# Ternary weights kept as signs, the binarised weight in one step, a division on GpSimd, and new engine orders

### What is the reference?

```python
# layer 1: 16 heads, softmax over 128 keys
attn = jax.nn.softmax(scores, axis=-1)
# layer 2f
alpha = jnp.mean(jnp.abs(w), axis=1, keepdims=True)
bw = jnp.where(w >= 0, 1.0, -1.0) * alpha          # returned as (bw - w) + w
out = jnp.einsum('bsi,oi->bso', x, bw) + bias
# layer 3f
abs_mean = jnp.maximum(jnp.mean(jnp.abs(w)), 1e-5)
q = jnp.where(w > 0.7 * abs_mean, 1, jnp.where(w < -0.7 * abs_mean, -1, 0))
ternary = w + (q * abs_mean - w)
h = jnp.square(jax.nn.relu(jnp.einsum('bsd,hd->bsh', x, ternary(w_fc))))   # 640 wide
out = jnp.einsum('bsh,dh->bsd', h, ternary(w_proj))
```

### What does the change do?

The ternary weights are left as signs (-1, 0, 1), which drops two of four VectorE instructions for each; the product of the two means is held in `late` and is multiplied in where the last product is added to x. The binarised weight is written in one step, without subtracting and adding w. The division of layer 1's softmax rows moves from VectorE to GpSimd, behind a semaphore of its own. All four orders and WARM are set anew.

```diff
+        late = sb("late", 1)[:, :]
+        latent_inverse = sem_each("latent_inverse")
 # GpSimd
+                elif name == "1 p":
+                    g = of[1]
+                    for a in range(2):
+                        pool.wait_ge(latent_inverse[s], 2 * g + a + 1)
+                        part = heads(rows_of(s, "1", g)[:, a * 512:(a + 1) * 512], 4)
+                        own = slice(g * GROUP + a * 4, g * GROUP + a * 4 + 4)
+                        G.tensor_tensor(part, part, spread(inverse[s][:, own], P), ALU.mult).then_inc(rows_divided[s], 1)
 # VectorE, "prep sums"
+                    now(V.tensor_scalar(late, scale[:, 0:1], scale[:, 0:1], None, ALU.mult))
+                    V.tensor_scalar(late, late, scale[:, 1:2], None, ALU.mult)
 # VectorE, "prep 3" (once for each of the two weights)
                     now(V.tensor_scalar(tmp, w, ternary[:, 4 + i:5 + i], None, ALU.is_lt))
-                    now(V.scalar_tensor_tensor(out=tmp, in0=w, scalar=ternary[:, 2 + i:3 + i], in1=tmp, op0=ALU.is_gt, op1=ALU.subtract))
-                    now(V.scalar_tensor_tensor(out=tmp, in0=tmp, scalar=ternary[:, i:i + 1], in1=w, op0=ALU.mult, op1=ALU.subtract))
-                    V.tensor_tensor(w, w, tmp, ALU.add).then_inc(w3f_ready, 1)
+                    V.scalar_tensor_tensor(out=w, in0=w, scalar=ternary[:, 2 + i:3 + i], in1=tmp, op0=ALU.is_gt, op1=ALU.subtract).then_inc(w3f_ready, 1)
 # VectorE, "prep 2"
-                        ins = V.tensor_scalar(tmp[:, own], tmp[:, own], -1.0, alpha[:, b:b + 1], ALU.add, ALU.mult)
-                    now(ins)
-                    now(V.tensor_tensor(tmp, tmp, w, ALU.subtract))
-                    V.tensor_tensor(w, tmp, w, ALU.add).then_inc(w2f_ready, 1)
+                        ins = V.tensor_scalar(w[:, own], tmp[:, own], -1.0, alpha[:, b:b + 1], ALU.add, ALU.mult)
+                    ins.then_inc(w2f_ready, 1)
 # VectorE, "1 p"
                         now(V.tensor_reduce(sums[s][:, own], part, X_AXIS, ALU.add))
-                        now(V.reciprocal(inverse[s][:, own], sums[s][:, own]))
-                        V.tensor_tensor(part, part, spread(inverse[s][:, own], P), ALU.mult).then_inc(rows_divided[s], 1)
+                        V.reciprocal(inverse[s][:, own], sums[s][:, own]).then_inc(latent_inverse[s], 1)
 # VectorE, "store"
-                    update(s, "3f out")
+                    bank = filled(vec, "3f out", s)
+                    V.scalar_tensor_tensor(out=x[s][:, :], in0=bank[:, 0:WIDTH], scalar=late, in1=x[s][:, :], op0=ALU.mult, op1=ALU.add)\
+                        .then_inc(emptied("3f out", s), 1)
 # WARM, first entries (61 products before in all, 68 after)
-WARM = {('0 zT', 0): 11, ('0 ref', 0): 1, ('0 ref rows', 0): 2, ('0 k', 0): 1, ...
+WARM = {('0 zT', 0): 17, ('0 ref', 0): 7, ('0 k', 0): 2, ('0 ref rows', 0): 1, ('0 v', 1): 1, ('prep sel',): 1, ...
 # DVE_ORDER, where the second "prep 3" and "prep 2" stand
-    ... ('1f ask', 0), ('1f z', 0), ('prep sums',), ('prep 3', 0), ('1f rows', 0), ... ('1f rows', 1), ('prep 2',), ...
-    ... ('1f router', 1), ('prep 3', 1), ('1f route', 1), ('2 ask', 0), ...
+    ... ('1 k', 1), ('0f pick', 1), ('prep sums',), ... ('1 s', 1, 0), ('prep 2',), ('1 s', 1, 1), ...
+    ... ('1f ask', 0), ('1f z', 0), ('prep 3', 0), ('prep 3', 1), ('1f rows', 0), ... ('1f router', 1), ('1f route', 1), ...
 # PE_ORDER, the start
-    ('0 zT', 0), ('0 ref', 0), ('0 sup', 0), ('0 ref rows', 0), ('0 k', 0), ('0 q', 0), ('0 sup', 1), ('0 s', 0),
+    ('0 zT', 0), ('0 ref', 0), ('0 sup', 0), ('0 k', 0), ('0 q', 0), ('0 sup', 1), ('0 s', 0), ('0 ref rows', 0),
```

More of the change, by code:

```diff
@@ L112 @@
     ('0 s', 1, 0), ('0 s', 1, 1), ('0 ao', 0, 0), ('0f ask', 0), ('0f z', 0), ('0f zT', 0), ('0 ao', 1, 0),
[8 rows of a table removed]
[8 rows of a table added]
     ('1f gate', 1, 1), ('2 s', 0, 0), ('2 av', 0, 0), ('2f ask', 0), ('2f z', 0), ('2 ask', 1), ('2 z', 1),
[4 rows of a table removed]
[4 rows of a table added]
 ]
 ACT_ORDER = [
[17 rows of a table removed]
[18 rows of a table added]
 ]
 POOL_ORDER = [
-    ('0 ask', 0), ('0 ask', 1), ('prep sel',), ('masks', 1), ('0 z', 0), ('0 ref rows', 0), ('0 z', 1), ('0f ask', 0),
-    ('0 ref rows', 1), ('0f ask', 1), ('1 ask', 0), ('masks', 0), ('1 ask', 1), ('1f ask', 0), ('1f ask', 1),
[4 rows of a table removed]
[7 rows of a table added]
 ]
@@ L179, in jobs @@
     return out
-WARM = {('0 zT', 0): 11, ('0 ref', 0): 1, ('0 ref rows', 0): 2, ('0 k', 0): 1, ('0f sel', 0): 1, ('0f onehot', 1): 1,
[4 rows of a table removed]
+WARM = {('0 zT', 0): 17, ('0 ref', 0): 7, ('0 k', 0): 2, ('0 ref rows', 0): 1, ('0 v', 1): 1, ('prep sel',): 1,
[4 rows of a table added]
 class Ring:
```

### Where does the old version spend its time?

How to read it: one execution, slowest core, us unless ns; L and a number is a source line. 1 busy time by engine, 2 the same in 40 slices (tenths; PEclk the granted TensorE clock), 3 DMA queues, 4 the chain that set the end, 5 groups by cost and what they waited for, 6 DMA issues and landing times.

```text
span 197.7 us, 3838 instructions; the slowest of 8 cores (193.9 to 197.7 us)
## 1 busy us (share of the span) xinstructions
PE 176.1 (89%) x1328; PEld 137.6 (70%) x1328; DVE 135.0 (68%) x551; ACT 85.7 (43%) x209; POOL 53.4 (27%) x88
## 2 busy tenths in 40 slices
PE   7399999997899997999897889899798989998794
PEld 7299877975469785757686645485686756676683
DVE  0214978898768999898878275799555878585331
ACT  0323457834454969553181612351402363674130
POOL 3110295208200000100625502001022488873100
PEclk9958999999999999999999999999999999999999
DMA  6872899999820000000000000000000000000001
GB/s 139 168 250 44 257 255 361 354 327 341 345 103 3 0 2 0 0 3 0 0 3 2 2 0 0 3 0 0 0 0 3 2 0 3 0 5 0 0 3 53
DMA packets 5747, 14.99 MB, mean 76 GB/s; under 512 B 2528, under 2 KB 4192, under 8 KB 5216
## 3 DMA queue, kind: packets, MB, share of 16 engines
q1 hardware_dynamic: 5440, 14.33, 24.0%
q10 hardware_dynamic: 288, 0.41, 0.6%
HBM read 14.48 MB, written 0.26 MB: 75 GB/s over the span
## 4 chain that ended last, share of the span: by engine, by line
PE 54%; DVE 22%; issue 7%; ACT 6%; POOL 5%; DMA 4%; SPq 0%; POOLq 0%; DVEq 0%; ACTq 0%
PE general_psum L1019 11%; PE general_psum L1034 7%; PE general_psum L1026 6%; DMA w<-in_w 4%; PE score_psum L1034 4%; PE score_psum L1156 4%; PE general_psum L1296 4%; PE score_psum L1280 3%; DVE prob_rows L754 3%; POOL prob_rows L505 3%; PE general_psum L1232 3%; PE score_psum L1055 2%; PE general_psum L1041 2%; DVE big L975 2%; PE score_psum L1101 1%
## 5 line engine op out<-in xcount | busy, mean ns | idle before, releaser
L452 POOL TENSOR_TENSOR rstd<-var_eps,minus_half 128x1 f32<-128x1 f32 (+1 forms) x18 | 10.6, 591 | 101.4 <-DVE var_eps L715 101.4
L505 POOL TENSOR_TENSOR prob_rows<-prob_rows,peak 128x512 f32<-128x512 f32 x24 | 24.3, 1039 | 11.9 <-DVE peak L754 11.9
L1019 PE MATMUL general_psum<-const,prob_rows 128*128 128x128 f32 x194 | 26.4, 275 | 0.9 <-POOL prob_rows L505 0.4
L1019 PEld LDWEIGHTS general_psum<-const,prob_rows 128*128 128x128 f32 x194 | 21.7, 141 | 5.8 <-issue 5.1
L754 DVE CUSTOM_DVE_ANT_0 prob_rows<-score_psum,mask 128x128 f32<-128x128 f32 x98 | 21.5, 285 | 3.8 <-PE general_psum L1019 2.4
L609 ACT ACTIVATE probs<-general_psum 128x512 f32<-128x512 f32 x32 | 17.7, 597 | 9.3 <-PE general_psum L1019 9.2
L1041 PE MATMUL general_psum<-ones 128*128 128x128 f32 x106 | 18.8, 317 | 1.7 <-POOL ones L438 1.0
L1041 PEld LDWEIGHTS general_psum<-ones 128*128 128x128 f32 x106 | 16.6, 228 | 4.1 <-issue 2.0
L527 ACT ACTIVATE zT<-general_psum 128x256 f32<-128x256 f32 x20 | 7.7, 383 | 21.1 <-PE general_psum L1019 19.1
L1034 PE MATMUL score_psum<-wm,zT 128*128 128x512 f32 x32 | 14.5, 595 | 0.0
L527 ACT ACTIVATE big<-general_psum 128x512 f32<-128x512 f32 x16 | 8.9, 591 | 7.6 <-PE general_psum L1019 7.4
(11 more groups left out here) (228 smaller groups left out, 370.8 us busy)
## 6 DMA issues: line engine op xcount, KB each, us to landing
wm<-in_wm SPq DMA_DIRECT2D x1, 3072.0 KB, 28.4
w1o<-in_w1o SPq DMA_DIRECT2D x1, 2560.0 KB, 17.1
w1q<-in_w1q SPq DMA_DIRECT2D x1, 1280.0 KB, 15.7
w3f<-in_w3f SPq DMA_DIRECT2D x1, 1280.0 KB, 15.9
w1f<-in_w1f SPq DMA_DIRECT2D x1, 840.0 KB, 19.1
w<-in_w SPq DMA_DIRECT2D x1, 832.0 KB, 28.0
w<-in_w SPq DMA_DIRECT2D x1, 768.0 KB, 10.4
rows<-in_rows SPq DMA_DIRECT2D x1, 652.0 KB, 9.5
```

Of the source, the lines that this page charges most:

```text
L452: G.tensor_tensor(rstd[s][:, 0:n], var_eps[s][:, 0:n], minus_half[:, 0:n], ALU.pow).then_inc(power_out[s], 1)
L505: G.tensor_tensor(part, part, spread(top[:, a * 4:a * 4 + 4], P), ALU.subtract).then_inc(rows_lowered[s], 1)
L1019: ins = T.transpose(bank[:, b * P:b * P + P], source[:, b * P:b * P + P], ident)
```

### How fast was the old version?

| what | value |
|---|---|
| time, median of 3 runs | 199.35 us (199.02 to 199.45) |
| the profiled execution's own time | 199.58 us |
| its span on the slowest core (core 5) | 197.7 us |
| spans of the 8 cores | 193.9 to 197.7 us |
| PE busy | 176.1 us (89%) |
| DVE busy | 135.0 us (68%) |
| ACT busy | 85.7 us (43%) |
| POOL busy | 53.4 us (27%) |
| chain that ended last | PE 54%, DVE 22%, issue 7%, ACT 6%, POOL 5%, DMA 4% |
| warm-up products, L1041, into the general banks | 106 instructions, two to a product, mean 317 ns |
| "prep 3" for the second weight, on the chain | 126.49 to 131.99 us |

### What was expected?

TensorE was taken to bound the kernel; 199.35 - 2.5 (clock) - 1.2 (ternary weight) - 0.2 (division) + 0.1 (scaling) = 195.55, rounded up to 195.8 us for later starts of some cores. Range 193.4 to 198.2 us.

### What happened to the run time?

The kernel now needs 2.9% less time.

The changed kernel takes 193.61 us (median of 4 runs, 193.46 to 198.07) against 199.4 us: the ratio is 0.9707, with a 95% interval of 0.9683 to 0.9731. That is 5.8 us less. In the run of 198.07 us one core had a mean clock of 0.983; the ratio and its interval leave that run out. The execution of the profile took 193.49 us.

The account below looks back on a forecast made before the run.

Parts of the forecast that it names:

- the two largest terms of the sum: The clock at the start, about 2.5 us, and the second ternary weight leaving the chain, 1.2 us.
- TensorE bounds the kernel, so VectorE's time returns only where TensorE idles: Whole kernel: TensorE is busy 176.1 of 197.7 us, so removed VectorE time counts only where TensorE idles.
- The low clock at the start: Around the first transposes: 12 more products of ones keep the clock up on every core, gaining about 2.5 us.
- that returns most of the 3.8 us: Keeping the clock up at the start returns most of the span difference between core 5 (197.7) and core 4 (193.9).
- 0.8 us by which the added products of ones delay the first useful one: At the start: the longer queue of products of ones delays the first useful product by about 0.8 us.
- The second ternary weight leaves the chain: At 126.5 us, where it stood for 5.5 us: counted as 1.2 us gained, since TensorE had other work beneath.
- The division: Layer 1: moving 5.5 us to GpSimd delays the last transposes some 0.4 us a half; 0.2 us net gain.
- The scaling at the end: At the kernel's end: multiplying the scale in there costs 0.1 us.
- The way to the other side: One core's clock still falls after a delayed first product, and new orders add waits: 200.5 us; chance of slower 0.10.

### Why the time came out inside the range, and 2.2 us below the point

The forecast was 195.8 us with a range from 193.4 us on, the time is 193.61 us: inside, by 0.2 us, and partly by luck, since the two largest terms of the sum were too large and the largest gain had no term. The main cause of the gain is the pair of new orders and freed VectorE time, not either alone. With the longer warm-up, the shorter arithmetic and the division on GpSimd, but in the old orders, the kernel took 197.76 us, and the median of the eight cores' spans was 194.55 us; the new orders, with the later warm-up products that were set along with them, take this to 193.61 us and 191.3 us. With VectorE's old work put back under the new orders, four of its cores spanned 201.4 to 203.2 us (the other four, at a granted clock of 0.81 to the end, are left out).

The traces show where the time went. Three products cut a core's span into stretches: layer 0's first scores, the second product with layer 1's output weight (w_out), and the first with the expert weights. Each stretch takes nearly the same on most cores of a kernel (but for the last row), so the median over the cores says it (us):

| kernel | first scores to second w_out | to first experts | to the end |
|---|---|---|---|
| before | 70.2 | 26.4 | 82.7 |
| old orders, all else of the change but the later warm-up | 70.1 | 26.4 | 82.4 |
| changed | 69.9 | 24.75 | 80.8 |
| changed, with layer 3's old order | 69.9 | 24.75 | 81.75 |
| changed, with the division back on VectorE | 72.5 | 24.9 | 80.8 |
| changed, with all of VectorE's work back (four cores) | 74.3 | 31.4 | 80.8 |

**TensorE bounds the kernel, so VectorE's time returns only where TensorE idles: right.** In the old orders the shorter arithmetic took 7.1 us of busy time from VectorE and 0.05 us from the median core (195.05 to 195.0 us), and the division's move 0.45 us.

**The low clock at the start, 2.5 us: the mechanism right, the term mis-sized.** Before, TensorE idled for 2.2 us until the first weights came, and on core 5 the granted clock then read 0.50 (1.2 GHz) from 10 to 15 us; in the profiled execution after the change it reads 1.00 (2.4 GHz) on all cores. With the old warm-up put back at the start of the changed kernel the time is 195.37 us, 1.8 us more. But the longer warm-up alone in the kernel before gave no difference that can be told (ratio 0.9966, 0.9914 to 1.0019): the median core gained 0.7 us (1.4 us by the mean over the runs that the ratio uses), the slowest ended at 196.9 instead of 197.7 us. The step that was too large is "that returns most of the 3.8 us": it took the whole distance between the slow and the fast cores as the clock's. With the clock mended at the start, a core whose loads came late took the place of the one with the low clock. In the profiled execution TensorE waited 1.4 us there for the load of one weight, and an exponential came 0.6 us after its input, behind sums over another late weight in ScalarE's line. In five of the ten runs of that kernel the slowest core still had a mean clock of 0.991 or less. One trace of such a core (same warm-up, with the shorter arithmetic) has both in one place: TensorE waited 1.69 us for the late load, and behind it the clock read 0.66 over 25 to 30 us. The other part of this term, 0.8 us by which the added products of ones delay the first useful one, isn't seen on the slowest core after: it waits 0.57 us for its first rows with those products done.

**The second ternary weight leaves the chain, 1.2 us: wrong in size where it stood.** The chain of waits had it for 5.5 us at 126.5 us, yet making it short there, together with all the other arithmetic, was worth 0.05 us on the median core and 0.3 us between the first expert product and the end, since TensorE had two large expert products to do beneath it.

**The division, 0.2 us net: small in the old orders (0.45 us), not in the new ones.** With the division alone put back on VectorE in the changed kernel, the median core rose by 2.5 us, to 193.8 us.

**The scaling at the end, 0.1 us: right.** VectorE's last two instructions take 484 ns each instead of about 420 ns.

**The new orders: no term at all. This is the step that is missing.** The prediction read the diff's order lists only for where the ternary weights went. Together with the later warm-up products, which were not taken apart from them, they gave 3.25 us on the median core. Nearly all of it lies behind the second w_out product: 0.9 us is layer 3's order (81.75 against 80.8 us above; put back alone it moved the median core to 191.9 us), and 2.3 us come between that w_out product and layer 3's last scores. Which moves in there earn them was not tested. The gain ahead of that point is 0.2 us. Two moves there can be named: they take the product and the exponential off the places behind the late loads. With only those moves made in the old orders, with the longer warm-up, all cores of the profiled execution ended within 1.0 us, though 1.05 us later in the median, since 2.75 us of sums now stood ahead of the second stream's copy. The spread shrank with the change but didn't go: the slowest core was 2.65 us above the median in the one profile without the new orders and 0.65 to 1.5 us in its three other runs, and 0.4, 0.75, 1.1 and 5.2 us in the four runs with them.

**The way to the other side, a clock that still falls on one core: it exists, but didn't set the result.** One of the four runs of the changed kernel took 198.07 us, with core 1 at a mean clock of 0.983 and a span of 196.3 us; at which point of that run the clock fell isn't known, as it has no trace. The time of 200.5 us named for this case wasn't reached.

### What carries over to other kernels?

A row of the chain of waits gives the length of a piece of work, not its worth. Before counting on it, ask what the bound engine does in that time; here 5.5 us on the chain were worth at most 0.3 us until the orders were set anew around them. Orders that are tuned for freed time depend on it: take the change and the reordering as one thing, and test the parts from both ends, since the same VectorE work gave 0.5 us when it was taken out of the old orders and cost 10.6 us when it was put back into the new ones. When the slowest core sets the time, look at each core's reason for being late: in the kernel before, the low clock at the start was the slowest core's, and with it mended a late load was, through its wait and at times through a clock that fell behind it. Mending the first alone gave no difference that could be told in the time.

A kernel whose cores run the same program can be read by stretches between products of the bound engine. In the kernel before, the two stretches behind the second w_out product repeated within 0.1 us from core to core where the spans differed by up to 3.8 us, and so they show gains that the times of a few runs leave unclear.

### What did the runs show of the hardware?

- TensorE's idle time costs more than itself. During 5.08 us of idle time behind VectorE, in the middle of a kernel, the granted clock fell from 1.00 to 0.50, read 0.50 over 95 to 100 us and was back at 1.00 from 105 us on (the changed kernel with all of VectorE's work put back, core 5). The stretch around it, from the second w_out product to the first expert product, took 6.75 us more than in the changed kernel, and the four transposing instructions right behind the idle time took 1.08 instead of 0.60 us. The Trainium skill says in "TensorE: Matmul & The Clock Gate", section "Why this matters for your kernels", that idle gaps between bursts of matmuls take the engine back to its low clock. The trace agrees.
- A shorter wait near the start can do it too. In the changed kernel with the division put back, core 7 had the longer warm-up and its first products ran at 1.00, then it waited 1.98 us for the rest of the first layer's weights, and the clock read 0.67 over 15 to 20 us. So the longer warm-up protects a core only up to its next late load. Rows of core 7:

```profile
11.91 0.61 PE L1052 MATMUL general_psum<-ones 128*128 128x128 f32 x4
14.50 1.72 PE L1037 MATMUL general_psum<-tB,w 128*128 128x128 f32 x8 [1.98 <-DMA w<-in_w]
16.02 1.91 PE L1037 MATMUL general_psum<-tA,w 128*128 128x128 f32 x8
```

- The length of the wait doesn't decide alone. With the longer warm-up and the shorter arithmetic in the old orders, one core waited 1.69 us for a load and its clock then read 0.66 over 25 to 30 us; with the division moved as well, another waited 2.30 us at the same place, and its clock stayed at 1.00.
- GpSimd's division did not slow VectorE's sums beside it. The sum over the same rows took 679 ns on average before and 676 ns after. On core 6 after the change, GpSimd divides from 65.94 to 70.28 us, and VectorE's sums at 67.09 and 68.26 us, beside it, take 0.69 us each, where the one at 64.97 us, ahead of it, took 0.68 us. The Trainium skill warns in "Perfetto Trace Analysis", section "Optimizing Scalar/DVE Operations", that the two engines share a read port, so that moving work between them might not help; no cost of that kind is seen in these rows.
